# The mask of a score bank: written by the scalar engine instead of added by a product

**Trace summary.** One profiled execution on the slowest core, in us unless ns is written; L12 is line 12 of the kernel. 1 busy time (PEld: TensorE's weight loads), 2 busy tenths in 40 slices (PEclk: granted clock), 3 DMA queues, 4 the chain that ended last, 5 costly groups with the idle time before them and its releaser, 6 DMA issues.

```text
span 1386.5 us, 22309 instructions
## 1 busy us (share of the span) xinstructions
PE 1331.2 (96%) x8176; PEld 1104.2 (80%) x8176; DVE 897.0 (65%) x1645; ACT 746.8 (54%) x1515; POOL 355.8 (26%) x263
## 2 busy tenths in 40 slices
PE   6999999999999978999999999999999999999996
PEld 5788888888888856788788787787888888888885
DVE  6978888887888887766866877767522232223445
ACT  4777676767768686656656766642211221223332
POOL 3101000100110104666766776511110120110000
PEclk9999999999999999999999999999999999999998
DMA  4110000000000013000200300010010020000001
GB/s 157 62 32 1 1 0 0 0 0 0 0 0 0 7 46 118 31 1 31 92 1 31 114 32 0 17 46 23 24 46 0 2 67 0 24 0 0 31 31 61
DMA packets 15495, 39.24 MB, mean 28 GB/s; under 512 B 2240, under 2 KB 2624, under 8 KB 14912
## 3 DMA queue, kind: packets, MB, share of 16 engines
q1 hardware_dynamic: 15424, 38.30, 8.4%
HBM read 34.10 MB, written 4.19 MB: 28 GB/s over the span
## 4 chain that ended last, share of the span: by engine, by line
PE 81%; DVE 12%; ACT 3%; issue 2%; POOL 1%; DMA 0%; DVEq 0%; POOLq 0%; ACTq 0%
PE PB L63 17%; PE PB L65 17%; PE PB L64 17%; PE PB L1512 6%; PE PB L1514 6%; PE PB L610 5%; PE PB L573 2%; PE PB L627 2%; PE PB L598 2%; DVE anmx L476 1%; DVE tT L1153 1%; DVE taKTT L468 1%; DVE X L1170 1%; PE PB L1384 1%; DVE taPT L482 1%
## 5 line engine op out<-in xcount | busy, mean ns | idle before, releaser
L1153 DVE SCALAR_TENSOR_TENSOR tT<-PB,tsgu,tT 128x512 f32<-128x512 f32 x224 | 157.9, 746 | 101.0 <-PE PB L1514 93.0
L876 POOL TENSOR_TENSOR tT<-tT 128x512 f32<-128x512 f32 x112 | 171.5, 1531 | 141.8 <-DVE tT L1153 141.8
L965 ACT ACTIVATE tT<-PB,tsgu 128x512 f32<-128x512 f32 x224 | 141.9, 685 | 114.5 <-PE PB L1514 108.3
L385 ACT ACTIVATE taPR<-PB,anmx 128x128 f32<-128x128 f32 (+1 forms) x512 | 174.5, 429 | 37.4 <-DVE anmx L476 35.1
L1512 PE MATMUL PB<-tXTH,tQ 128*128 128x512 f32 x448 | 177.2, 395 | 10.4 <-DVE tT L1153 7.7
L1514 PE MATMUL PB<-tXTL,tQ 128*128 128x512 f32 x448 | 174.6, 390 | 0.0
L1348 DVE TENSOR_TENSOR tHF<-PB,tSG 128x512 f32<-128x512 f32 x40 | 27.7, 692 | 180.8 <-PE PB L65 180.8
L476 DVE TENSOR_REDUCE anmx<-PB 128x2 f32<-128x512 f32 (+1 forms) x192 | 128.5, 685 | 18.1 <-PE PB L593 11.2
L316 POOL TENSOR_TENSOR taRA<-taRA,taRB 128x512 f32<-128x512 f32 x31 | 39.7, 1282 | 390.8 <-DVE taRB L451 390.8
L63 PE MATMUL PB<-tXTH,tGUH 128*128 128x512 f32 x320 | 125.2, 391 | 0.0
L65 PE MATMUL PB<-tXTH,tGUL 128*128 128x512 f32 x320 | 124.6, 389 | 0.0
(11 more groups left out here) (178 smaller groups left out, 3181.8 us busy)
## 6 DMA issues: line engine op xcount, KB each, us to landing
tRGI<-in_gu SPq DMA_DIRECT2D x14, 512.0 KB, 4.7
tRG<-in_gu SPq DMA_DIRECT2D x10, 512.0 KB, 3.5
X<-in_x SPq DMA_DIRECT2D x8, 512.0 KB, 3.5
X<-in_wqkvo SPq DMA_DIRECT2D x4, 1024.0 KB, 6.8
out<-X SPq DMA_DIRECT2D x8, 512.0 KB, 2.8
tRDI<-in_d SPq DMA_DIRECT2D x14, 256.0 KB, 2.8
tSC<-in_sd SPq DMA_DIRECT2D x14, 256.0 KB, 4.1
tRD<-in_d SPq DMA_DIRECT2D x10, 256.0 KB, 3.3
```

The costliest lines, as they stand in the source:

```text
L385: ins = nc.scalar.activation(PR[:, j, h * w:(h + 1) * w], SC[j][:, h * w:(h + 1) * w], ACT.Exp, bias=nmx[:, j, h:h + 1])
L876: nc.gpsimd.tensor_tensor(t[:, 0, :], t[:, 0, :], t[:, 1, :], ALU.add).then_inc(self.s_sum, 1)
L965: nc.scalar.activation(self.T[:, m % 4, p, :], PB[k][:, :], ACT.Identity, scale=self.sgu[:, c:c + 1]).then_inc(self.s_ta, 1)
L1153: nc.vector.scalar_tensor_tensor(t, PB[k][:, :], self.sgu[:, c:c + 1], t, ALU.mult, ALU.add).then_inc(self.s_tv, 1)
```

**Timings so far.**

| | before |
|---|---|
| time, median of 3 runs (lowest to highest) | 1387.96 us (1387.55 to 1388.95) |
| the profiled execution: time, span | 1388.33 us, 1386.5 us |
| PE busy, of the span | 1331.2 us (96%) |
| DVE busy | 897.0 us (65%) |
| ACT busy | 746.8 us (54%) |
| mask products of bank 0 (L589) | 64, from 31.6 to 501.9 us |
| mean granted TensorE clock | 0.994 |

**Task.**

```python
x = x + _L0_attn_ref(_layernorm(x), wq, wk, wv, wo)    # the change acts here
x = x + _L0_ffn_ref(_layernorm(x), ...)                # gated FFN, int4 weights
x = x + _L1_attn_ref(_layernorm(x), ...)               # series of powers, and an FFN
x = x + _L1_ffn_ref(_layernorm(x), ...)                # top-2 of 8 experts
...
# in _L0_attn_ref: q and k are rotated (rope), then
scores = einsum('bqhd,bkhd->bhqk', q, k) * scale
scores = where(causal, scores, finfo.min)
out = einsum('bhqk,bkhd->bqhd', softmax(scores), v).reshape(b, s, d) @ wo
```

**Patch.** The product that lays down the mask in bank 0 stays only for the very first unit (b = 0, u = 0). For all others a new step `mask.u` of ACT copies the mask, repeated for four heads, into bank 0 after the exponentials of unit u have been read; the two score products of the next unit then accumulate on what stands in the bank. `sc_free[0]` is now counted up by this copy, and a new semaphore `pr_full` by the exponentials of bank 0, for which `flip.3u` and the copy wait. There are 64 copies, eight a sequence; the lists of PE, DVE and POOL are unchanged.

```diff
             flip.0 at.0 stack.0.0.0 stack.0.0.1 score.3 score.4 mask.1 score.5 turn.0.0.0.0 at.1 flip.3
...
+            turn.0.0.0.1 turn.0.0.1.0 score.6 score.7 mask.2 score.8 stack.0.1.0 turn.0.0.1.1 stack.0.1.1 vals.0
+            pv.0 flip.6 turn.0.1.0.0 turn.0.1.0.1 score.9 pv.1 mask.3 turn.0.1.1.0 turn.0.1.1.1 flip.9 pv.2
+            score.10 xt.0 score.11 score.12 xt.1 mask.4 flip.12 score.13 score.14 score.15 score.16 mask.5 pv.3
+            stack.1.0.0 stack.1.0.1 flip.15 score.17 score.18 score.19 mask.6 pv.4 turn.1.0.0.0 flip.18
+            turn.1.0.0.1 turn.1.0.1.0 stack.1.1.0 turn.1.0.1.1 stack.1.1.1 score.20 score.21 turn.1.1.0.0 mask.7
+            pv.5 vals.1 score.22 turn.1.1.0.1 turn.1.1.1.0 pv.6 turn.1.1.1.1 flip.21 score.23 next-score.0
+            next-score.1 next-mask.0 pv.7 next-score.2
...
-                    ins.then_inc(sc_free[j], 1)
+                    ins.then_inc(pr_full if j == 0 else sc_free[j], 1)
+                elif kind == "mask":
+                    u, = a
+                    act.wait_ge(pr_full, b * 8 + (u + 1))
+                    nc.scalar.copy(SC[0][:, :].rearrange("p (h n) -> p h n", h=4),
+                                   maskb[:, :].unsqueeze(1).to_broadcast([P, 4, P])).then_inc(sc_free[0], 1)
...
                     pe.wait_ge(sc_free[j], b * 8 + (u + 1))
                     if j == 0:
-                        nc.tensor.matmul(bank[:, :].rearrange("p (h n) -> p h n", h=4), identb[:, :],
-                                         maskb[:, :].unsqueeze(1).to_broadcast([P, 4, P]), start=True, stop=False)
+                        opens = isinstance(b, int) and b == 0 and u == 0
+                        if opens:
+                            nc.tensor.matmul(bank[:, :].rearrange("p (h n) -> p h n", h=4), identb[:, :],
+                                             maskb[:, :].unsqueeze(1).to_broadcast([P, 4, P]), start=True, stop=False)
                         for c in range(2):
                             pr = 2 * (u % 4) + c
                             ins = nc.tensor.matmul(
                                 bank[:, c * 256:(c + 1) * 256].rearrange("p (h n) -> p h n", h=2),
-                                QT[:, hf, pr, 0:P], KTT[:, hf, pr, :, 0:P], start=False, stop=c == 1)
+                                QT[:, hf, pr, 0:P], KTT[:, hf, pr, :, 0:P], start=False, stop=c == 1,
+                                skip_group_check=not opens)
...
                     u, j = n // 3, n % 3
-                    pe.wait_ge(sc_free[j], b * 8 + (u + 2))
+                    if j == 0:
+                        pe.wait_ge(pr_full, b * 8 + (u + 1))
+                    else:
+                        pe.wait_ge(sc_free[j], b * 8 + (u + 2))
```

More of the change, by code:

```diff
@@ L147, in attention_phase @@
         tp_free = [sem(f"tp_free{i}") for i in range(2)]
-        ou_full, ou_free = sem("ou_full"), sem("ou_free")
+        ou_full, ou_free, pr_full = sem("ou_full"), sem("ou_free"), sem("pr_full")
         tl_full, tl_free = sem("tl_full"), sem("tl_free")
@@ L183, in attention_phase @@
         SCALAR_STEPS = steps("""
[L184 to L190, removed]
+            flip.0 at.0 stack.0.0.0 stack.0.0.1 score.3 score.4 mask.1 score.5 turn.0.0.0.0 at.1 flip.3
+            turn.0.0.0.1 turn.0.0.1.0 score.6 score.7 mask.2 score.8 stack.0.1.0 turn.0.0.1.1 stack.0.1.1 vals.0
[5 more added lines that the diff above has]
+            next-score.1 next-mask.0 pv.7 next-score.2
         """)
@@ L206, in attention_phase @@
         SCALAR_PROLOGUE = steps("""
[L207 to L210, removed]
+            high.0.0.2 xt.0 high.0.2.4 xt.1 high.1.0.4 high.2.0.4 const stack.1.0.0 stack.1.0.1 stack.1.1.0
+            stack.1.1.1 turn.1.0.0.0 turn.1.0.0.1 turn.1.0.1.0 turn.1.0.1.1 vals.1 turn.1.1.0.0 turn.1.1.0.1
+            turn.1.1.1.0 turn.1.1.1.1 next-score.0 next-score.1 next-mask.0 next-score.2
         """)
```

**Effect.** Run time stayed within half a per cent, down by 0.19%.

| | before | after |
|---|---|---|
| median of 15 runs each (lowest to highest) | 1388.32 us (1386.55 to 1389.19) | 1385.03 us (1383.28 to 1387.35) |
| ratio of times, 95% interval | | 0.9981 (0.9973 to 0.9988) |
| the profiled execution: time, span | 1388.33 us, 1386.5 us | 1386.13 us, 1384.3 us |

The kernel became faster, by 3.3 us between the medians, where 9 were forecast. The first part of the page after shows the trade itself: 63 products fewer on PE, 64 instructions more on ACT.

The account below looks back on a forecast made before the run. The attention phase was taken as bound by PE, busy 97.9 of 100 us. 1387.96 us less 13.2 for 63 products plus 4.1 for ACT's delays gave 1378.9, so about 1379 us, range 1374.5 to 1386.5.

Parts of the forecast that it names:

- 13.2 us off PE: Attention phase, PE: 63 mask products removed, each worth the 0.21 us it moves the end in the chain, 13.2 us together.
- 4.1 us back for copies that hold ACT up: Attention phase, ACT: copies hold up the steps behind them; one full delay of 0.59 us per sequence, seven times, 4.1 us.
- later stages that only move earlier: Stages behind the attention phase: they only move earlier, with no cost counted for them.
- PE bounds this phase: Attention loop: PE is the bound, busy 97.9 of 100 us, against DVE 83.8 and ACT 73.2.
- The copy to OT at a sequence's end, held up by `mask.0`: Sequence end: `mask.0` ahead of `pv.7` touches the chain through the copy to OT, delaying it by up to 0.59 us.
- `mask.3` ahead of the KTT copy: ACT's list: `mask.3` ahead of `turn.0.1.1.0`, for which DVE's KTT copies already wait 5.5 us in 300; delay up to 0.59 us.
- PE would seldom wait for the mask itself: Bank 0 scores: PE's next score comes several ACT steps after the copy, so it should seldom wait; no cost counted.
- The way to slower, in which half of the copies reach PE: Attention phase: ACT's delays reach DVE's stretch and PE in 32 copies, 18.9 against 13.2 us, about 1394 us; slower's chance 0.11.
- ACT's load of 80% as such would cost: Loop, rival from the experiments: each copy delays something wherever it stands; with moves, at most 1.16 us gained a sequence.
- the last sequence, with ACT at 97% (19.3 of 20 us), would eat the gain of the others: Last sequence, rival from the experiments: most missing gain is lost here; putting it back on products gives 1381 us or less.

**Why the prediction was right in direction and too large.**

The prediction was 1379 us: 13.2 us off PE, 4.1 us back for copies that hold ACT up, and later stages that only move earlier. Measured were 1385.03 us against 1388.32.

**The main cause of the gain** is the PE time of the mask products. With neither product nor copy the kernel gained 1.45 us in each of six sequences of the loop, seven times 0.21 us, and 9.3 us in all (ratio 0.9933). That PE bounds this phase, and that a product is worth its step in the chain and not its longer overlapped duration, was right.

**The step that failed first: all 63 products were taken to move the end, 13.2 us.** Measured with neither product nor copy were 9.3 us (7.2 to 11.4, from four runs). One product in each sequence stood where PE waits for DVE's stretch in any case: the fifth unit's score starts when DVE's copy to KTT ends, and without its mask product PE then waits 0.2 us for exponentials that come off the same stretch, where it did not wait before. That is 0.21 us in each of the six. The last sequence gave 0.58 us in place of about 1.5 (from its first output transposes to the next phase 64.06 us before, 63.48 without); there PE waits more, and was busy 16.6 and 15.0 us of the two stretches of 20 us from 480 us on. The other 1.7 us or so can't be placed: what the first sequence gave is hidden by differences between executions, since at its end two profiles that ran the same program up to there differ by 0.86 us, with a granted clock of 0.91 and 0.94 in the first 60 us.

**The cost of the copies was of the right size, in part by luck.** Forecast were 0.59 us a sequence, one full delay; in the loop they took 1.45 - 0.81 = 0.64 us, but less than a third of it where the forecast had it. The copy to OT at a sequence's end, held up by `mask.0`, was named, and costs 0.19 us of it: putting `mask.0` behind it raised the gain from 1.16 to 1.35 us. The other place named, `mask.3` ahead of the KTT copy, cost nothing, since ACT had idle time before that step, and DVE waited the same 5.5 us in 300. The cost lay at `mask.4` in its stead: behind the cast `xt.1` in ACT's list, it ended at 304.04 us and the sixth unit's score began at 304.08. Putting it one step forward returned 0.35 us a sequence. The forecast had said that PE would seldom wait for the mask itself; it did so once in every sequence, and about 0.10 us of that stayed even after the move. With these two moves, and the last sequence by products, the kernel kept 1.35 of the 1.45 us and took 1380.89 us.

**The step that failed last: the stages behind only move earlier.** With six times 0.81 = 4.9 us from the loop the changed kernel was 4.5 to 4.7 us ahead until near 900 us in its two profiles. There one load of weights (from in_fuse) that took 2.82 us before took 4.46 and 4.24 us, and 1.7 and 1.4 us of the lead went. PE idled some 2 us behind it. In one profile the granted clock then stayed at 1.00 and no more was lost; in the other it fell to 0.50 in a window of 3 us, and 1.6 us more went. So the lead fell to 2.8 and to 1.7 us, by 1.7 and 3.0 us. That is read step by step from two of the 26 timed executions of this kernel; in how many others the load was slow is not on record. With the last sequence back on products the loop and that sequence took as long (0.82 us gained in each, 63.99 us), the load took 2.80 us, and the lead was kept to the end; that kernel ran at 0.9964 (0.9951 to 0.9978) of the time before, against 0.9981 (0.9973 to 0.9988) and 0.9977 (0.9968 to 0.9986). The times point the same way, but the intervals overlap a little. Why the load is slow is only argued, below.

**The rivals.** The way to slower, in which half of the copies reach PE, did not come: the copies on top of the products cost 3.6 us in all. That ACT's load of 80% as such would cost falls with the 1.35 us kept under the same load. That the last sequence, with ACT at 97% (19.3 of 20 us), would eat the gain of the others falls as well: 63.96 us with copies, 63.99 with six products back and 64.06 before. It eats its own: of the 0.58 us that it gave without copies, 0.1 us is left with them.

**What to carry to other kernels.**

Work taken off the bounding engine is worth its step in the chain at each place where that engine waits for nothing, so count the places where it soon waits for another engine in any case, and leave those out. When an engine that runs in order takes on a step, look for the step's consumer and put it ahead of the next work that nobody waits for so early: here one place in a list was worth 0.35 us in each pass. A lead is safe only at the end: follow it through the later stages, since one load that lands late can take a part of it back.

**What was not expected of the hardware.**

The load that was slow has a 16 KB packet of the instruction queue beside it. In the three profiles in which it took 4.21 to 4.46 us, that packet began 0.9 to 1.4 us after the load's issue; in the five in which it took 2.59 to 3.09 us it began 4.0 us or more before the issue, or 0.0 to 0.3 us before it, or 2.0 us after it. The load issued 1.3 us ahead of it bears this out: in the two kernels with the last sequence on products the packet began 0.9 and 1.2 us after the issue of that one, and it took 3.43 and 3.72 us, where the other six profiles have 2.47 to 2.74. The changed kernel's DMA of half a microsecond inside the load (packets, MB, share of 16 engines) shows the packet, whose time, 18.9% of 16 engines in 0.5 us, is 1.5 us on one of them:

```profile
q1 hardware_dynamic: 46, 0.09, 89.7%
q8 instruction: 1, 0.02, 18.9%
```

So it looks as if fetching the program's own code delayed a load, and as if the other steps of the unrolled last sequence had moved that fetch. No run moved the packet alone, so this is a coincidence seen in all sixteen loads (five late with the packet at that place, eleven not), not a shown cause.

One row of code in the change is explained by the Trainium skill, PSUM — Partial Sum Buffer, The four PSUM rules: ScalarE's writes leave the status bits alone that decide between adding and overwriting, and only products change them. By that page a score product that doesn't open the bank adds to the copied mask where an earlier product has set the bits, and the first unit's mask product, which stays, writes the whole bank. No run here shows the bits: none had the copies without that first product.
